# Moving the pieces between key tiles, the mask copies behind the queries, and three DMA issues from SyncE to ScalarE

### What does this kernel compute?

```python
x = x + self_attention(layernorm(x))
q = layernorm(x)
Q, K, V = proj(q, Wq, bq), proj(ctx, Wk, bk), proj(ctx, Wv, bv)   # (32, 16, 56 or 1500, 8)
scores = einsum('bhqd,bhkd->bhqk', Q, K) / sqrt(8)
scores = where(mask == 0, -1e9, scores)
x = x + (einsum('bhqk,bhkd->bhqd', softmax(scores), V) merged) @ Wo.T + bo
x = x + ffn(layernorm(x))
```

### What does the change do?

The nine pieces stand in tiles 0, 1, 2 (turned), 3, 5, 6 (keys) and 8, 9, 11 (values) in place of 0, 1, 3, 4, 5, 6 and 7, 8, 9. Their PSUM bank alternates from piece to piece across steps (`bank_of`), and the waits of the pieces follow it; the wait for all three value thirds moves from the start of a step to its first weighing. ScalarE copies turns 0 and 1 after tile 1's exponential and turn 2 after tile 2's. GpSimd's mask copies also wait for `qe_ready`, the end of the query split. The store of the split queries and their two loads are issued by ScalarE after the exponentials of tiles 4 and 9, no longer by SyncE. The matmul and the judgement of the score bound move from tile 8 to tile 9.

```diff
--- before.py
+++ after.py
@@ -334,7 +334,15 @@
         FLAG_AT = 8
 
 
-        TURNED, KEYED, VALUED = {0: 0, 1: 1, 3: 2}, {4: 0, 5: 1, 6: 2}, {7: 0, 8: 1, 9: 2}
+        TURNED, KEYED, VALUED = {0: 0, 1: 1, 2: 2}, {3: 0, 5: 1, 6: 2}, {8: 0, 9: 1, 11: 2}
+
+
+        COPIED = {1: (0, 1), 2: (2,)}
+
+
+        def bank_of(s, piece):
+
+            return psA[:, (s.u + piece) % 2, :]
 
         block = es.enter_context(nc.Block())
 
@@ -401,16 +409,6 @@
 
                     sp.wait_ge(mask_used, n2)
                     load_mask(n2)
-                if s.has(1):
-
-
-                    sp.wait_ge(qe_ready, n2)
-                    sp.dma_start(qhl_st[s.par(1)], qhl[:, :, :, :].rearrange("d h t n -> d h (t n)")
-                                 ).then_inc(q_st[s.par(1)], 16)
-                    sp.wait_ge(q_st[s.par(1)], st_1)
-                    for h in range(2):
-                        sp.dma_start(qs[2 * GR * h:2 * GR * (h + 1), s.par(1), :, :], qhl_v[s.par(1), h]
-                                     ).then_inc(qs_ld[s.par(1)], 16)
                 if s.has(2):
 
 
@@ -471,6 +469,7 @@
 
                     pool.wait_ge(mb_ready, s.b + 2)
                     at_least(pool, sc_done, KT * s.b)
+                    pool.wait_ge(qe_ready, s.b + 2)
                     pool.sem_inc(rep_open, 1)
                     for g in range(G):
                         nc.gpsimd.tensor_copy(stack[CROW:ROWS, s.par(1), g * S2:(g + 1) * S2].bitcast(I32),
@@ -555,20 +554,31 @@
                         nc.scalar.activation(
                             probs[:, t % 6, :].rearrange("p (h n) -> p h n", h=2),
                             psS[0:KP, 2 * (t % 2):2 * (t % 2) + 2, 0:G * GQ // 2], ACT.Exp).then_inc(exp_done, 1)
-                    if s.has(2) and t in TURNED:
-                        j = TURNED[t]
-
-                        act.wait_ge(tr_done, NJ * (b + 2) + j + 1)
-                        at_least(act, vp_done, NJ * (b + 1))
-                        nc.scalar.copy(ctxT[:, s.u, j * JW:(j + 1) * JW], psA[:, j % 2, 0:JW]).then_inc(ctxT_ev, 1)
+                    if s.has(2) and t in COPIED:
+                        for j in COPIED[t]:
+
+                            act.wait_ge(tr_done, NJ * (b + 2) + j + 1)
+                            at_least(act, vp_done, NJ * (b + 1))
+                            nc.scalar.copy(ctxT[:, s.u, j * JW:(j + 1) * JW], bank_of(s, j)[:, 0:JW]).then_inc(ctxT_ev, 1)
                     elif s.has(2) and t in KEYED:
                         j = KEYED[t]
                         act.wait_ge(kp_done, NJ * (b + 2) + j + 1)
 
                         if j == 0:
                             at_least(act, k_st[s.par(1)], 16 * (s.half(1) + 1))
-                        nc.scalar.activation(khl[:, 0, j * JW:(j + 1) * JW], psA[:, (j + 1) % 2, 0:JW], ACT.Identity,
+                        nc.scalar.activation(khl[:, 0, j * JW:(j + 1) * JW], bank_of(s, 3 + j)[:, 0:JW], ACT.Identity,
                                              bias=bk_c[:, :]).then_inc(khi_ev, 1)
+                    if s.has(1) and t == 4:
+                        act.wait_ge(qe_ready, b + 2)
+                        act.dma_start(qhl_st[s.par(1)], qhl[:, :, :, :].rearrange("d h t n -> d h (t n)")
+                                      ).then_inc(q_st[s.par(1)], 16)
+                    if s.has(1) and t == 9:
+
+                        at_least(act, sc_done, KT * b)
+                        act.wait_ge(q_st[s.par(1)], 16 * (s.half(1) + 1))
+                        for h in range(2):
+                            act.dma_start(qs[2 * GR * h:2 * GR * (h + 1), s.par(1), :, :], qhl_v[s.par(1), h]
+                                          ).then_inc(qs_ld[s.par(1)], 16)
 
             run_steps(act, step)
 
@@ -711,11 +721,13 @@
                     if j == 0:
                         pe.wait_ge(ctx_ld[s.u], 32 * (s.half(2) + 1))
                         at_least(pe, klo_ev, NJ * (b + 2))
+                        at_least(pe, v_ev, NJ * b + 2)
+                    if j == 1:
                         at_least(pe, v_ev, NJ * (b + 1))
                     if j == 2:
                         pe.wait_ge(ctxT_ev, NJ * (b + 2) + 1)
                     for n in range(TPB):
-                        last = nc.tensor.transpose(psA[:, j % 2, n * KP:(n + 1) * KP], cin[:, s.u, TPB * j + n, :],
+                        last = nc.tensor.transpose(bank_of(s, j)[:, n * KP:(n + 1) * KP], cin[:, s.u, TPB * j + n, :],
                                                    ident[0:KP, 0:KP])
                     last.then_inc(tr_done, 1)
                 elif t in KEYED and s.has(2):
@@ -724,7 +736,7 @@
                     pe.wait_ge(ctxT_ev, NJ * (b + 2) + min(j + 2, NJ))
                     if j == 2:
                         pe.wait_ge(klo_ev, NJ * (b + 2) + 1)
-                    nc.tensor.matmul(psA[:, (j + 1) % 2, 0:JW], wkT[:, :], ctxT[:, s.u, j * JW:(j + 1) * JW],
+                    nc.tensor.matmul(bank_of(s, 3 + j)[:, 0:JW], wkT[:, :], ctxT[:, s.u, j * JW:(j + 1) * JW],
                                      start=True, stop=True).then_inc(kp_done, 1)
                 elif t in VALUED and s.has(1):
                     j = VALUED[t]
@@ -734,12 +746,12 @@
                             pe.wait_ge(klo_ev, NJ * (b + 2) + 2 + j)
                         else:
                             at_least(pe, klo_ev, NJ * (b + 2))
-                            at_least(pe, v_ev, NJ * (b + 1))
+                            at_least(pe, v_ev, NJ * b + 2 + j)
                     else:
                         pe.wait_ge(v_ev, NJ * (b + 1) + 1)
                     for n in range(TPB):
                         k0 = (TPB * j + n) * KP
-                        last = nc.tensor.matmul(psA[0:KP, j % 2, n * D:(n + 1) * D], ctxT[:, s.par(1), k0:k0 + KP],
+                        last = nc.tensor.matmul(bank_of(s, 6 + j)[0:KP, n * D:(n + 1) * D], ctxT[:, s.par(1), k0:k0 + KP],
                                                 wvT[:, :], start=True, stop=True)
                     last.then_inc(vp_done, 1)
 
@@ -750,6 +762,7 @@
                 if t == 0:
 
                     at_least(pe, raw_ready, b)
+                    pe.wait_ge(v_ev, NJ * (b + 1))
                 for a in range(2):
                     for j in range(4):
                         g = 4 * a + j
@@ -808,7 +821,7 @@
 
                     pe.wait_ge(qs_ld[s.u], 32 * (s.half(0) + 1))
 
-                    pe.wait_ge(v_ev, NJ * (b + 1))
+                    pe.wait_ge(v_ev, NJ * b + 2)
                     pe.wait_ge(stack_ld[s.u], 32 * (s.half(0) + 1))
                     pe.wait_ge(rep_done, G * (b + 1))
                 for t in range(KT):
@@ -856,7 +869,7 @@
                     if s is LAST and t == KT - 2:
                         for n in range(2):
                             ffn_tokens(n)
-                    if t == 8 and s.has(2):
+                    if t == 9 and s.has(2):
                         if s in WEIGHT_STEPS:
                             pe.wait_ge(tern_ev, WEIGHT_STEPS.index(s) + 2)
 
@@ -1254,7 +1267,7 @@
                         j = KEYED[t]
 
                         dve.wait_ge(khi_ev, NJ * (b + 2) + j + 1)
-                        nc.vector.scalar_tensor_tensor(khl[:, 1, j * JW:(j + 1) * JW], psA[:, (j + 1) % 2, 0:JW],
+                        nc.vector.scalar_tensor_tensor(khl[:, 1, j * JW:(j + 1) * JW], bank_of(s, 3 + j)[:, 0:JW],
                                                        bk_c[:, :], khl[:, 0, j * JW:(j + 1) * JW], ALU.add,
                                                        ALU.subtract).then_inc(klo_ev, 1)
                         largest(s, j)
@@ -1268,12 +1281,12 @@
                         dve.wait_ge(vp_done, NJ * (b + 1) + j + 1)
                         nc.vector.tensor_copy(
                             vt[:, s.par(1), TPB * j:TPB * (j + 1), :, 0:GR].rearrange("p t g r -> p (t g) r"),
-                            psA[0:KP, j % 2, :].rearrange("p (n r) -> p n r", r=GR)).then_inc(v_ev, 1)
+                            bank_of(s, 6 + j)[0:KP, :].rearrange("p (n r) -> p n r", r=GR)).then_inc(v_ev, 1)
                     if t == 4 and s.has(-1):
                         divided(s)
                     if t == 7 and s.u == 0 and s.has(-1):
                         residual(s)
-                    if t == 8 and s.has(2):
+                    if t == 9 and s.has(2):
                         judged(s)
                     if t == FLAG_AT and s.has(1):
```

### What did one profiled run look like?

One profiled execution on the slowest core, in us unless ns is written; L12 is line 12 of the kernel. 1 busy time (PEld: TensorE's weight loads), 2 busy tenths in 40 slices (PEclk: granted clock), 3 DMA queues, 4 the chain that ended last, 5 costly groups with the idle time before them and its releaser, 6 DMA issues.

```text
span 752.4 us, 28375 instructions
## 1 busy us (share of the span) xinstructions
PE 679.3 (90%) x11182; PEld 531.1 (71%) x11183; DVE 561.7 (75%) x1257; ACT 503.8 (67%) x734; POOL 219.1 (29%) x280
## 2 busy tenths in 40 slices
PE   3886699999999999999999999999999999987877
PEld 1663477777777777777777777777777777776456
DVE  6678888777777777777877777777778777763653
ACT  1344467676767677777676777777767777757687
POOL 4102413333333333333333333333333333330000
PEclk9778889999999999999999999999999999999999
DMA  7104877878787878788888888888888888660001
GB/s 162 42 0 110 202 175 186 195 181 201 163 202 183 201 184 197 189 195 191 194 193 191 195 184 192 192 186 195 184 190 192 188 194 186 153 144 3 1 14 37
DMA packets 106725, 119.81 MB, mean 159 GB/s; under 512 B 31264, under 2 KB 84288, under 8 KB 106688
## 3 DMA queue, kind: packets, MB, share of 16 engines
q1 hardware_dynamic: 106688, 119.29, 68.3%
HBM read 90.11 MB, written 29.16 MB: 159 GB/s over the span
## 4 chain that ended last, share of the span: by engine, by line
PE 58%; ACT 16%; DVE 14%; issue 8%; POOL 1%; DMA 1%; ACTq 1%; DVEq 0%; SPq 0%; POOLq 0%
PE psV L756 17%; PE psS L819 15%; PE psA L742 12%; ACT probs L555 7%; DVE rec L1179 3%; DVE khl L1257 3%; PE psA L718 3%; ACT khl L570 3%; DVE kmax L1143 2%; ACT ctxT L563 2%; ACT stack L591 2%; PE psM L773 1%; PE psS L883 1%; DVE den L1176 1%; PE psS L909 1%
## 5 line engine op out<-in xcount | busy, mean ns | idle before, releaser
L555 ACT ACTIVATE probs<-psS 125x896 f32<-125x896 f32 x384 | 348.1, 921 | 179.9 <-PE psS L819 178.1
L476 POOL COPY stack<-mb 57x750 int32<-57x750 int32 x256 | 202.1, 844 | 397.1 <-PE psS L819 318.3
L819 PEld LDWEIGHTS psS<-qs,stack 121*128 121x128 bf16 x3072 | 170.3, 99 | 94.4 <-issue 57.9
L819 PE MATMUL psS<-qs,stack 121*128 121x112 bf16 x3072 | 212.0, 215 | 26.4 <-ACT probs L555 17.4
L756 PE MATMUL psV<-probs,vt 125*32 125x112 f32 x6144 | 174.9, 262 | 0.2 <-ACT probs L555 0.2
L756 PEld LDWEIGHTS psV<-probs,vt 125*32 125x32 f32 x6144 | 143.7, 110 | 35.3 <-ACT probs L555 27.9
L742 PE MATMUL psA<-wvT,ctxT 128*125 128x128 f32 x768 | 106.7, 282 | 8.1 <-DVE khl L1257 7.7
L727 PE MATMUL psA<-ctxT,wkT 128*128 128x500 f32 x192 | 102.7, 618 | 2.4 <-DVE khl L1257 2.4
L742 PEld LDWEIGHTS psA<-wvT,ctxT 128*125 128x125 f32 x768 | 91.3, 188 | 13.9 <-DVE khl L1257 13.4
L1269 DVE COPY vt<-psA 125x512 f32<-125x512 f32 x96 | 66.0, 688 | 25.0 <-PE psA L742 23.4
L1257 DVE SCALAR_TENSOR_TENSOR khl<-psA,bk_c,khl 128x500 bf16<-128x500 f32 x96 | 70.3, 732 | 10.0 <-ACT khl L570 8.5
(11 more groups left out here) (188 smaller groups left out, 517.3 us busy)
## 6 DMA issues: line engine op xcount, KB each, us to landing
stack<-khl_scratch SPq DMA_DIRECT2D x64, 750.0 KB, 8.7
khl_scratch<-khl SPq DMA_DIRECT2D x32, 750.0 KB, 3.9
cin<-in_ctx_dram SPq DMA_DIRECT2D x32, 672.0 KB
mask_in<-in_mask_BxSxS_ik_dram SPq DMA_DIRECT2D x32, 281.2 KB
qhl_scratch<-qhl SPq DMA_DIRECT2D x32, 112.0 KB, 4.9
qs<-qhl_scratch SPq DMA_DIRECT2D x64, 56.0 KB, 2.0
cin<-in_ctx_dram SPq DMA_DIRECT2D x32, 78.0 KB
mask_in<-in_mask_BxSxS_ik_dram SPq DMA_DIRECT2D x32, 46.9 KB
```

What stands on the lines that cost most here:

```text
L476: nc.gpsimd.tensor_copy(stack[CROW:ROWS, s.par(1), g * S2:(g + 1) * S2].bitcast(I32), mb[CROW:ROWS, :].bitcast(I32)).then_inc(rep_done, 1)
L555: nc.scalar.activation(probs[:, t % 6, :].rearrange("p (h n) -> p h n", h=2), psS[0:KP, 2 * (t % 2):2 * (t % 2) + 2, 0:G * GQ // 2], ACT.E ...
L819: last = nc.tensor.matmul(psS[:, 2 * (t % 2) + g // 4, (g % 4) * GQ:(g % 4 + 1) * GQ], keys_of(s.u, g, t), qs[0:ROWS, s.u, g, :], start=Tr ...
```

### How long did it take before?

| what | value |
|---|---|
| median time | 755.52 us |
| profiled execution, its own time | 754.43 us |
| its span | 752.4 us |
| PE busy | 679.3 us (90%) |
| PEld busy | 531.1 us (71%) |
| DVE busy | 561.7 us (75%) |
| ACT busy | 503.8 us (67%) |
| POOL busy | 219.1 us (29%) |
| ACT exponentials (L555), one | 921 ns, x384 |
| ACT turns copied (L563), one | 585 ns, x96 |
| ACT high key halves (L570), one | 685 ns, x96 |
| POOL mask copies (L476), one | 844 ns, x256 |
| PE idle ahead of scoring (L819), put down to the exponentials | 17.4 us in all |
| PE idle ahead of the value pieces (L742), put down to the low halves L1257 | 7.7 us in all |
| issue to landing: qhl_scratch store, qs load, khl_scratch store, stack load | 4.9, 2.0, 3.9, 8.7 us (median) |
| SyncE's issue of the query store (L408), one | 0.40 us |
| DMA queue q1, share of 16 engines | 68.3% |
| granted TensorE clock, 100 to 680 us | 1.00 |

### What was expected?

TensorE bounds the kernel, with about 17.8 us of work in a step of 18.78. Getting 0.8 us back in each of 31 steps saves 25 us, about 731; predicted 732 us, range 718 to 754.

### Did it help?

The kernel now needs 1.0% more time.

The changed kernel takes 762.00 us, the median of 5 runs (759.85 to 767.66), against 754.44 us before in the same comparison: a ratio of 1.0102, interval 1.006 to 1.0145. It is slower by 1%. The execution shown here took 767.66 us, its span is 765.8 us.

A forecast was written before the change was run, and what follows sets the result against it.

The forecast's parts named there:

- the room: TensorE's step mid-run: 18.78 us against about 17.8 of own work, leaving about 1.0 us of waiting, nearly all between key tiles 0 and 7.
- what the spread of the pieces gives: Every tile except 1 gets one piece or one weighing, spreading ScalarE's 14.9 us; 0.8 us of the 1.0 a step back.
- the mask copies are off the path: Mask copies behind the queries end VectorE's query passes about 2 us sooner, off TensorE's path, sparing ScalarE a tile 4 wait.
- the transfers behind ScalarE's issues: Three issues of about 0.4 us move to ScalarE, giving 16.1 us a step, under 17.8; transfers keep their sizes.
- its strongest rival: Query loads after tile 9, beside context loads, take 4.5 us instead of 2.0; every step waits 2.0, about 793 us.
- Its 2.5 us between the loads and the next scoring: Split-query loads leave after tile 9's exponential and 0.8 us of issues, about 2.5 us ahead of the next step's first scoring.

### Why was the prediction wrong?

The prediction was 732 us with a range of 718 to 754; the kernel takes 762.0.

**The cause.** The loads of the split queries, moved to ScalarE behind tile 9, share the 16 DMA engines with the 750 KB context load that SyncE issues. In nearly every second step SyncE gets there about 0.7 us earlier. In the step shown the two loads then land 5.3 us (median) after their issue, the second of them at 349.62 us, 6.1 us after the first issue, and the scoring starts at 350.04. TensorE had 4.2 us of work left, so it waits 2.36 us there, and 36.5 us in all, in 16 waits. With only the context load moved behind the stack loads, everything else left as changed, the landings are 1.8 to 3.3 us, one wait of 1.3 us is left of the 16, and the kernel takes 728.55 us: 33.5 us less than the changed kernel. The 750 KB store of the keys, also issued ahead of the query loads, is not what holds them: in the quick step it leaves 1.7 us ahead of them (363.31 and 365.01) and they land in 2.2 us.

**Right: the room and what the spread of the pieces gives.** The prediction added TensorE's own work in a step to 17.8 us and expected 0.8 of the 1.0 us of waiting back. Measured with the context load out of the way: 17.86 us a step against 18.78 in the middle of the run, so 0.92 back, and 26.3 us over the whole kernel (754.82 to 728.55), 0.85 for each of 31 steps. With the pieces spread and all issues and mask copies as before the kernel took 734.42 us against 754.82: the spread alone is worth 20 us. In that kernel TensorE's waits for the exponentials fell from 17.4 to 5.1 us and those of the value pieces for VectorE's low key halves from 7.7 to 0.3.

**Right: the mask copies are off the path.** The prediction took VectorE's query passes to be slow where GpSimd copies the masks, and their end to be off TensorE's path. They fell from 839 to 250 ns at the median; with all DMA issues on SyncE the kernel's time with and without the move is 735.93 and 734.42 us, the same within their spread. The two engines do get into each other's way: GpSimd's copies now run beside another VectorE pass, the product of the attention output, whose median rose from 274 to 779 ns. The Trainium skill, "SBUF — State Buffer", section "Who interferes with whom", says that a VectorE instruction with two SBUF inputs contends with a GpSimd instruction that reads SBUF. The product reads two tiles in SBUF, and the trace agrees: beside the copies its median is 779 ns, without them it was 274. The query passes read one tile, and for them the measured times alone speak: 839 ns beside the copies, 250 without.

**The step that failed: the transfers behind ScalarE's issues.** The prediction's sum added nothing for the query loads: it kept the 2.0 us that they took to land before. That time belonged to their place: in the kernel before, SyncE issued them 2.6 or 3.9 us ahead of the context load, on the same queue. The timeline before has:

```profile
334.14 0.83 SPq L412 DMA_DIRECT2D qs<-qhl_scratch  x2
335.08 0.38 SPq L418 DMA_DIRECT2D khl_scratch<-khl  x1
336.77 0.33 SPq L366 DMA_DIRECT2D cin<-in_ctx_dram  x1
...
353.18 0.83 SPq L412 DMA_DIRECT2D qs<-qhl_scratch  x2
354.13 0.38 SPq L418 DMA_DIRECT2D khl_scratch<-khl  x1
357.04 0.34 SPq L366 DMA_DIRECT2D cin<-in_ctx_dram  x1
...
```

The prediction did name late query loads beside the context load as its strongest rival, with a landing of 4.5 us, a wait of 2.0 in every step and 793 us in all, and gave "slower" a chance of 0.12. The mechanism and the size of one wait were near (2.36 in the step shown); what it had wrong is how often: 16 waits and not 31. Its 2.5 us between the loads and the next scoring were also counted late, from the end of the exponential and of 0.8 us of issues. The issue did not wait for the exponential ahead of it (it began at 343.49, the exponential ran from 343.43 to 344.35), and from the start of the first issue TensorE had 4.2 us of work. "Beside the loads of the context" hid the question that decides: which is issued first. Two things alternate from step to step. SyncE reaches its context load 1.8 us after its key store in one step of the pair and 2.8 us in the other; and ScalarE issues the query loads 2.5 us after that store in the first (340.96 to 343.49) and 1.7 in the second (363.31 to 365.01). Either shift alone would put the context load behind the query loads, if only by 0.3 or 0.1 us. The trace before shows the first alternation too, 1.7 and 2.9 us (335.08 to 336.77, 354.13 to 357.04).

The Trainium skill, "DMA: Bandwidth & Descriptors", section "Issuing engines are not separate DMA queues", says that DMAs of the scalar and sync engines run on the same 16 engines and interleave. This trace agrees: q1 carried 86.3% and q10 10.2% of the engines' time from 343.5 to 350 us, and the loads took 5.3 us on a queue with nothing else in it at the time.

**Left out: the clock.** The prediction priced a wait at its length. After the wait of 2.36 us that ended at 350.04 us the granted clock was 0.51 (the 1.2 GHz level) over 352.0 to 354.7 us, and from the step's first scoring to the small matmul of tile 2 (L857) it took 5.50 us (350.04 to 355.54) where the next one took 3.90 (369.21 to 373.11): 1.6 us more on a wait of 2.36. It does not happen behind every wait: from 500 to 600 us the clock was 1.00 with three waits in it. Over the hundreds from 100 to 600 us it was 0.95, 0.98, 0.97, 0.98 and 1.00, against 1.00 throughout before. A denser TensorE is not what lowered it: at 99.5% busy, without the waits, it was 1.00.

**Open.** With the query loads two tiles earlier and the context load left alone the kernel took 730.94 us, which the spread of the runs does not separate from 728.55; with all issues on SyncE it took 735.93, some 7 us above the best. In that run the query store landed 9.3 us after its issue, against 4.9 before, and about 9 us of waiting for the query loads stayed between 100 and 660 us (2.6 us put down to them and 6.6 to a value copy that the scoring does not wait for). The waits of TensorE listed for that stretch sum to 19.1 us there and to 12.3 in the kernel of 728.55 us, which comes near the 7; no run took the late store away to show it. Issuing the context load behind the stack loads also lets these leave without it ahead of them; that part of the 33.5 us was not separated.

### What carries over to other kernels?

A small load that gates the next step has the landing time of its place in the traffic: before moving it, list what other queues issue around its new place, in every step of an unrolled pair, and which comes first. One cure here was not an earlier small load but a later issue of the big transfer, for which TensorE showed no wait afterwards. And where a new schedule takes the bottleneck engine's slack away, check each load that the slack had been hiding, and count a wait at more than its length if the clock falls behind it.

### What did the runs show of the hardware that was not expected?

- A DMA issue of ScalarE started 0.06 us after the start of a 0.92 us exponential that stood ahead of it in the program (343.43 and 343.49), and ScalarE's next exponential, at 345.00, had been waiting 0.65 us for TensorE, so in this step the 0.82 us of issues delayed nothing.
- 112 KB of query loads took 2.2 us with the context load 1.1 us behind them and 5.3 us with it 0.7 us ahead, though it was in another engine's queue.
- The same program text reached the same issue 1.8 us after its predecessor (the context load after the key store) in one half of a two-step loop and 2.8 us in the other.
